# Issuing half of the gram copies from ScalarE's queue instead of SyncE's

### What is the reference?

```python
H = HEAD_NUM                      # 16 heads
D = F // H                        # 16
kx = modulated_linear(x, s, k_aff_w, k_aff_b, k_w, k_b)
kx = kx.reshape(B, N, H, D)
q = k = v = kx
scores = jnp.einsum('bnhd,bnjd->bnhj', q, k) / math.sqrt(D)
A = jax.nn.softmax(scores, axis=-1)
out = jnp.einsum('bnhj,bnjd->bnhd', A, v).reshape(B, N, F)
out = modulated_linear(out, s, o_aff_w, o_aff_b, o_w, o_b)
...
x = x + _L0_cond_ref(...)         # this attention
x = x + _L1_cond_ref(...)         # modulated linear, clipped
x = x + _L2_cond_ref(...)         # low-rank down, relu, up
x = x + _L3_cond_ref(...)         # low-rank decoded matrix
```

### What was edited?

The copies of a part into the left operand (side 0) stay on SyncE's queue. Those into the right one (side 1) go to ScalarE's: three h copies after its spread 0, two m copies after its spread 1, one l copy after the evacuation of layer 1. The first step's copies all stay on SyncE. ScalarE waits for the part, and before h for the scores that last read the operand.

```diff
+        def place(eng, a, c, side):
+            for g, o in enumerate((LEFT_PARTS, RIGHT_PARTS)[side]):
+                if o == c:
+                    eng.dma_start(gram[g:PARTS * D:PARTS, a.par, side], part[c][:, :, :, :]).then_inc(ld_gram[a.par], 16)
...
                 for c, done in (("h", h_done), ("m", m_done), ("l", l_done)):
                     sp.wait_ge(done, split)
-                    for side, order in enumerate((LEFT_PARTS, RIGHT_PARTS)):
-                        for g, o in enumerate(order):
-                            if o == c:
-                                sp.dma_start(gram[g:PARTS * D:PARTS, a.par, side], part[c][:, :, :, :])\
-                                    .then_inc(ld_gram[a.par], 16)
+                    place(sp, a, c, 0)
+                    if start:
+                        place(sp, a, c, 1)
...
+            def place_right(a, c, done):
+                act.wait_ge(done, a.i + 1)
+                if c == "h":
+                    wait(act, g_mm, CH * (a.i - 1))
+                place(act, a, c, 1)
...
                     spread_diagonal(s, 0)
+                if "P" in stages:
+                    place_right(following(s), "h", h_done)
+                if "B" in stages:
                     spread_diagonal(s, 1)
+                if "P" in stages:
+                    place_right(following(s), "m", m_done)
+                if "B" in stages:
                     exponent(s, 2)
...
                     evacuate_l1(c, 1)
+                if "P" in stages:
+                    place_right(following(s), "l", l_done)
                 if "B" in stages and not ends:
                     exponent(s, 3)
```

### What does the profiler show before the change?

The page is one execution under the profiler, slowest core; times in us unless marked ns, Lnnn a source line. Parts: engine busy times, 40 slices in busy tenths (PEclk is TensorE's granted clock), DMA queues, the critical chain, the costliest instruction groups (busy, mean ns, idle before and its releaser), DMA issues.

```text
span 331.6 us, 9369 instructions
## 1 busy us (share of the span) xinstructions
PE 254.0 (77%) x3981; PEld 195.4 (59%) x3981; DVE 212.1 (64%) x356; ACT 160.3 (48%) x278; POOL 134.7 (41%) x136
## 2 busy tenths in 40 slices
PE   3859963529489869869987998699699686864873
PEld 2716752417268658648856885587488475743642
DVE  0216466944259978957996899589869973861220
ACT  2413327522335856555764758294838443571021
POOL 8420405421761534722751575155527522540210
PEclk9766785755899999997998999799979996979889
DMA  6996986997898267978796879779888956005201
GB/s 168 399 225 157 223 199 149 208 223 139 172 204 236 71 128 196 222 215 199 192 227 177 202 185 242 171 206 234 209 198 194 242 135 142 20 1 83 93 0 63
DMA packets 62120, 57.60 MB, mean 174 GB/s; under 512 B 26768, under 2 KB 47296, under 8 KB 61950
## 3 DMA queue, kind: packets, MB, share of 16 engines
q1 hardware_dynamic: 61822, 56.78, 71.6%
q0 software_dynamic: 256, 0.22, 0.2%
HBM read 17.79 MB, written 8.92 MB: 81 GB/s over the span
## 4 chain that ended last, share of the span: by engine, by line
PE 30%; SPq 26%; DMA 17%; issue 10%; DVE 7%; POOL 5%; ACT 3%; ACTq 0%; POOLq 0%; DVEq 0%
SPq L372 14%; DMA gram<-part_l 12%; PE psum L1064 8%; SPq L299 6%; PE psum L996 6%; PE psum L1018 5%; DMA o_t<-o_rows 3%; DMA up_row<-rows_dram 3%; SPq L405 2%; PE psum L1074 2%; PE psum L1034 2%; SPq L355 2%; ACT diag L610 2%; PE psum L1115 2%; DVE z L760 1%
## 5 line engine op out<-in xcount | busy, mean ns | idle before, releaser
L610 ACT ACTIVATE diag<-z_t 32x512 f32<-32x512 f32 x128 | 80.2, 626 | 23.0 <-DVE z_t L777 20.4
L482 POOL TENSOR_TENSOR z<-z,row_inv 128x512 f32<-128x512 f32 x32 | 35.3, 1104 | 102.5 <-DVE row_inv L770 102.5
L599 ACT ACTIVATE z<-z 128x512 f32<-128x512 f32 x32 | 20.2, 632 | 81.1 <-DVE z L760 81.0
L1018 PE MATMUL psum<-gram 98*32 98x32 bf16 x2048 | 38.3, 245 | 20.3 <-DMA gram<-part_l 12.2
L1034 PE MATMUL psum<-diag,keys_v 128*16 128x128 f32 x1024 | 37.5, 297 | 20.0 <-ACT diag L610 20.0
L1018 PEld LDWEIGHTS psum<-gram 98*32 98x32 bf16 x2048 | 35.1, 158 | 26.8 <-issue 12.4
L1034 PEld LDWEIGHTS psum<-diag,keys_v 128*16 128x16 f32 x1024 | 28.5, 113 | 28.7 <-ACT diag L610 20.0
L1064 PE MATMUL psum<-o_t,w_mod 128*128 128x256 f32 x128 | 33.2, 418 | 10.0 <-DMA o_t<-o_rows 8.8
L996 PE MATMUL psum<-x_t,w_mod 128*128 128x256 f32 x128 | 39.6, 477 | 0.4 <-DVE w_mod L896 0.4
L789 DVE COPY o_rows<-psum 128x512 f32<-128x512 f32 x32 | 33.4, 1043 | 5.3 <-PE psum L1034 4.9
L1064 PEld LDWEIGHTS psum<-o_t,w_mod 128*128 128x128 f32 x128 | 26.7, 212 | 15.8 <-DMA o_t<-o_rows 9.7
(11 more groups left out here) (115 smaller groups left out, 335.6 us busy)
## 6 DMA issues: line engine op xcount, KB each, us to landing
gram<-part_h SPq DMA_DIRECT2D x48, 264.0 KB, 5.6
gram<-part_m SPq DMA_DIRECT2D x32, 264.0 KB, 7.5
gram<-part_l SPq DMA_DIRECT2D x16, 264.0 KB, 6.7
x_in<-in_x_dram SPq DMA_DIRECT2D x8, 512.0 KB, 10.6
keys_dram<-keys SPq DMA_DIRECT2D x32, 128.0 KB, 6.7
keys_v<-keys_dram SPq DMA_DIRECT2D x8, 512.0 KB, 3.5
o_t<-o_rows SPq DMA_DIRECT2D x32, 128.0 KB, 4.3
out_dram<-out_sb SPq DMA_DIRECT2D x8, 512.0 KB, 9.1
```

What stands on the lines that cost most here:

```text
L482: pool.tensor_tensor(z[:, b], z[:, b], row_inv[:, b, :].unsqueeze(2).to_broadcast([P, GC, 32]), ALU.mult).then_inc(norm_done, 1)
L610: act.activation(diag[r, b, :, r], z_t[r, b], ACT.Copy).then_inc(diag_done, 1)
L1018: last = mm(psum[32 * q:32 * q + 32, SC + n % 2, 32 * g:32 * g + 32], left[:, :, q * G + grp], right[:, :, q * G + grp], start=True, stop= ...
```

### How fast was the old version?

| | before |
|---|---|
| median of 3 runs | 333.72 us (331.01 to 337.68) |
| the profiled execution | 333.33 us, span 331.6 us |
| TensorE (PE) busy | 254.0 us (77%) |
| VectorE (DVE) busy | 212.1 us (64%) |
| ScalarE (ACT) busy | 160.3 us (48%) |
| GpSimd (POOL) busy | 134.7 us (41%) |
| hardware DMA queue's packets | 71.6% of 16 engines' span |
| chain that ended last | PE 30%, SyncE's queue 26%, DMA 17%, issue 10%, DVE 7% |
| its largest lines | SPq L372 14%, DMA gram<-part_l 12% |
| gram copies from issue to landing | h 5.6, m 7.5, l 6.7 us (medians) |

### What was expected?

Two chains, the gram copies and o_t, bound a step of about 31 us. A delay of about 2.7 us less 0.6 to 1.5 us gained adds 1.2 to 2 us a step, roughly 8 on 333.7: 341.5 us, range 329 to 352.

### What happened to the run time?

New time over old: 1.0503, so slower.

The changed kernel takes 350.39 us (median of 4 runs, 347.96 to 357.29) against 333.75 us: a ratio of 1.0503 with a 95% interval of 1.038 to 1.0626, so about 5% slower. Medians are of all executions, while ratios leave out those more than 1.5% above the fastest of the same kernel, so that a ratio can differ a little from that of two medians. The profiled execution took 349.06 us, span 347.3 us.

The account below looks back on a forecast made before the run.

Parts of the forecast that it names:

- SyncE issue its last l copy some 4 us earlier: On SyncE's queue: six fewer copies let the last l copy go earlier, removing most of TensorE's 2.2 us gram wait.
- o_t as the next limit: Before project_o on TensorE: 7.4 us after the last o_rows copy, so gram's gain is only 0.6 to 1.5 us a step.
- five issues on ScalarE cost 3.1 us: On ScalarE's queue ahead of exponent 2: issues at 0.62 us each delay x2, o_rows and o_t by 2.5 to 3 us.
- VectorE's y at 163.67 us: On VectorE: y starts as ScalarE's evacuation ends, read as a sign that ScalarE has no room for issues.
- the cost that was named: On ScalarE: the copy issues' delay of about 2.7 us a step, set against gram's gain of 0.6 to 1.5 us.

### Why the kernel became slower, and what the prediction missed

The main cause: the copies into gram's right operand, once on ScalarE's queue, overtake the load of x_in (the input of a later step) on SyncE's. In three steps x_in then lands after 16.8 to 17.9 us instead of at most 11.3 us, and TensorE stands still in front of its transposes. While x_in was on its way in these steps, ScalarE's queue moved nearly all of the 1.6 MB of its six copies. With x_in loaded one step earlier and the six copies left on ScalarE's queue the loss shrank from 5.0% to 1.5% (337.6 us); the same earlier load in the kernel before changed nothing (334.54 us).

The mechanism as the traces show it: from 165 to 175 us the DMA engines were full before the change as well, and the earlier copies filled the room from 155 to 165 us, just where x_in is on its way. This is busy time by stretch in the kernel before (start:end us, length, busy us of the engines, PEclk, DMA share, GB/s).

```profile
155.00:160.00 5.00, 5.00 (x83) 4.21 (x82) 3.69 (x9) 4.77 (x9) 3.19 (x2) 1.00 0.70 209
160.00:165.00 5.00, 5.00 (x99) 4.31 (x103) 4.90 (x8) 3.93 (x8) 4.00 (x6) 1.00 0.84 210
165.00:170.00 5.00, 4.65 (x82) 3.33 (x72) 4.86 (x7) 1.15 (x3) 1.95 (x2) 1.00 1.07 215
170.00:175.00 5.00, 3.77 (x54) 2.69 (x55) 4.64 (x7) 4.83 (x9) 4.44 (x3) 1.00 1.10 263
175.00:180.00 5.00, 2.81 (x100) 2.15 (x101) 2.99 (x7) 2.19 (x4) 0.32 (x1) 1.00 0.53 142
180.00:185.00 5.00, 5.00 (x96) 4.34 (x89) 3.86 (x7) 0.90 (x2) 1.05 (x1) 0.66 0.82 150
```

And the same stretch in the kernel after:

```profile
155.00:160.00 5.00, 4.91 (x15) 4.08 (x16) 1.21 (x4) 1.64 (x3) 2.12 (x1) 0.66 0.95 254
160.00:165.00 5.00, 5.00 (x83) 4.14 (x81) 4.83 (x8) 4.06 (x7) 1.20 (x2) 1.00 1.04 242
165.00:170.00 5.00, 3.24 (x130) 2.74 (x128) 4.86 (x8) 1.03 (x2) 4.61 (x6) 1.00 1.00 237
170.00:175.00 5.00, 3.97 (x22) 2.53 (x24) 4.19 (x7) 1.60 (x4) 3.14 (x3) 0.72 1.07 246
175.00:180.00 5.00, 4.94 (x62) 3.21 (x60) 1.95 (x5) 4.77 (x9) 1.62 (x1) 0.94 0.22 58
180.00:185.00 5.00, 4.35 (x169) 3.78 (x166) 3.52 (x8) 2.53 (x4) 0.00 (x0) 1.00 0.35 99
```

The DMA share rises from 0.70 and 0.84 to 0.95 and 1.04 in the first two stretches and falls from 0.53 to 0.22 at 175 to 180 us: work is done sooner, gram's right copies among it, and x_in pays for it. TensorE's busy time drops from 4.65 to 3.24 us at 165 to 170 us, the wait for x_in. The mean granted clock was lower behind a wait in both kernels: in the first stretch after the change, behind the wait for o_t, it is 0.66 where it was 1.00, and project_o takes 5.39 us where it took 3.62 us. Before the change this stood behind the wait for gram instead (0.66 from 180 to 185 us, and the product of x_t and w_mod took 4.90 us where it takes 3.72 us after), so this cost moved more than it grew.

Point by point:

- The prediction had SyncE issue its last l copy some 4 us earlier, so that most of TensorE's wait for gram would go. The wait fell, from 12.2 to 1.1 us, but this step failed. In the three slow steps the last l copy went out 16.1, 17.1 and 16.2 us after project_o's start (171.20 less 155.09 in the first), where it had gone out after 16.0, 16.9 and 15.3 us (the second of the two issues from 168.96 us on began at 171.13, less 155.12). SyncE's other issues had become slower: at the first of these steps its two stores of the keys took 7.97 us where they took 2.64 us. By the packets in the traces the last of gram's copies ended 22.8 to 23.7 us after project_o's start, and before 22.9 to 23.6 us. What changed is TensorE: held up by x_in, it came to the next step's scores 26.2 to 28.3 us after project_o's start, where it had been there after 21.3 to 21.8 us and had to wait.
- The prediction had o_t as the next limit, 7.4 us behind the last o_rows copy: held. After the change it is 7.5 us (147.62 to 155.09), and the waits for o_t rose by 10.9 us. Such waits need not cost time: with the h copies alone on ScalarE's queue they were 16.1 us, at a measured +0.3%.
- The prediction had five issues on ScalarE cost 3.1 us ahead of the exponential and delay o_rows and o_t by 2.5 to 3 us: this step failed. It added an issue's length to ScalarE's own work, but an issue runs beside the spreads that ScalarE is still executing. Six tiny DMAs a step on ScalarE's queue, without the copies, gave 334.9 us, within 1% of before. One reading under it was off as well: VectorE's y at 163.67 us did not start as ScalarE's evacuation ended (163.15 us), but once VectorE was through its own row_sum and row_inv, the last of which began at 163.50 us.
- What it left out, without a term in its sum: the loads that stay behind on SyncE's queue. It looked at what the copies wait for, not at what else the DMA engines have to move at that time. Before the change x_in had 12.8 us of room and used 10.6 us (median), so a delay of some 2 us could cost nothing and a longer one had to. So parts of the change do not add up: the h copies alone on ScalarE's queue measured +0.3%, the m and l copies alone +1.3% (with x_in hardly late, 1.6 us of waits, but gram later, 18.2 us of waits), all six +5.0%.
- The time went the way that was forecast and lies in the range of 329 to 352 us, but by luck: the cost that was named was not there, and the one that was there was not in the sum. The central value, 341.5 us, was 9 us short.

The Trainium skill has a rule that bears on this cause. "DMA: Bandwidth & Descriptors", section "Issuing engines are not separate DMA queues", says that DMAs started from several engines run on the same 16 DMA engines and interleave, so that a second issuing engine saves only the time to issue; its section "Queues, rings and completion order" says that each DMA engine takes turns between the queues it has work for. The trace agrees: ScalarE's queue took 13.2% of the engines' time and SyncE's fell from 71.6% to 54.6%, with no rise of the DMA share above about 1.1, while x_in's median landing went from 10.6 to 13.9 us.

What stays open: the last 1.5% with x_in loaded earlier. TensorE's waits for o_t were 15.5 us there against 12.5 us in the kernel before with the same earlier load, and the loads of the gate rows (down_row and up_row), which stand just ahead of x_in in the same queue, kept GpSimd waiting 16.7 us against 10.4 us from 150 to 262 us; neither was tried by itself. The profiled executions of these two kernels do not show the difference at all: they took 334.1 us with the change and 334.65 us without it.

### What carries over to other kernels?

Before transfers move to a second queue, list what stays in the first one and how much room each transfer has until it is needed. Here x_in, issued ahead of all gram copies in one queue, landed within 11.3 us; beside a second queue it took up to 17.9 us. Where the DMA engines are nearly full, as here, a copy that is done sooner can be paid for by a transfer of the other queue. A load that can be issued a step ahead is then worth moving first: that cost nothing measurable in the kernel before and took back 3.5 of the 5.0% in the one after.

### What did the runs show of the hardware?

Issuing tiny DMAs from ScalarE's queue cost its compute nothing that could be measured: six a step changed the time by 0.35% (interval -0.16% to +0.86%), with issues of 0.57 us in the median running under spreads that were still being executed. And SyncE's issues can take much longer where the DMA engines are busier: the same two stores took 2.64 us in the kernel before, at a DMA share of 0.70, and 7.97 us in the one after, at 0.95. A step later in the kernel after it was three h copies that took 9.04 us to issue, and the stores took 2.91 us. That a backlog of the DMA engines holds the issues up is inferred, and no run tries it by itself.
